# A new order of the sync engine's transfers and of Pool's list in a pipelined attention and expert kernel

## The edit

SP issues `xr` and then `xw` at the beginning of a step, then the second half (t = 1) of the global queries, the global maxima, and the second half of the global keys. The local keys' copies (`spread_local(1, ...)`) stand ahead of the wait for the local maxima. On Pool, the scatter of a window is moved from the second half of its step to the beginning of the next step, so that the residual addition of a window stands ahead of its scatter, and the fourth low part stands ahead of the token and of the addition into `x1`.

```diff
             def step(s, par):
                 a, b, c, d, f = stages(s)
                 ahead = back(s, -2)
-                if c:
-                    maxima_in(1, c, par)
-                if b:
-
-                    if d:
-                        wait_alone(sp, s2_full, nth(d, UNITS, UNITS - 1))
-                    spread_global(0, 1, b, 1 - par)
-                    spread_global(1, 1, b, 1 - par)
-                if a and (ahead[0] is not None or ahead[1] < NW):
-
-                    wait_alone(sp, xn_ready, nth(a, 1))
-                    sp.dma_start(xw[:, par, :, :], x_w[bass.ds(num(ahead), 1)].rearrange("w p q f -> (w p) q f")
-                                 ).then_inc(x_in[par], 16)
-                if f and num(s) < NW + 3:
-                    rows_out(f)
-                if a:
-
-                    if c:
-                        wait_alone(sp, s2_full, nth(c, UNITS, LU - 1))
-                    spread_local(0, a, par)
-                if b:
-                    maxima_in(0, b, 1 - par)
-                if a:
-                    spread_local(1, a, par)
                 if d:
 
                     if exists(back(d, 2)):
                         wait_alone(sp, x1_ready, nth(back(d, 2), 1))
                     sp.dma_start(xr[:, 1 - par, :, :], x_w[bass.ds(num(d), 1)].rearrange("w p q f -> (w p) q f")
                                  ).then_inc(xr_in[1 - par], 16)
+                if a and (ahead[0] is not None or ahead[1] < NW):
+
+                    wait_alone(sp, xn_ready, nth(a, 1))
+                    sp.dma_start(xw[:, par, :, :], x_w[bass.ds(num(ahead), 1)].rearrange("w p q f -> (w p) q f")
+                                 ).then_inc(x_in[par], 16)
+                if b:
+
+                    if d:
+                        wait_alone(sp, s2_full, nth(d, UNITS, UNITS - 1))
+                    spread_global(0, 1, b, 1 - par)
+                if c:
+                    maxima_in(1, c, par)
+                if b:
+                    spread_global(1, 1, b, 1 - par)
+                if f and num(s) < NW + 3:
+                    rows_out(f)
+                if a:
+
+                    if c:
+                        wait_alone(sp, s2_full, nth(c, UNITS, LU - 1))
+                    spread_local(0, a, par)
+                    spread_local(1, a, par)
+                if b:
+                    maxima_in(0, b, 1 - par)
                 if a:
...
                     if num(s) > LATE:
                         scatter(back(f), 1 - par)
                     inv_std_again(f, par)
+                    if num(s) <= LATE and exists(back(f)):
+                        scatter(back(f), 1 - par)
                 if f and num(s) < NW + 3:
                     residual(f, par)
...
-                if f and (num(s) < LATE or num(s) == NW + 3):
+                if num(s) == NW + 3:
                     scatter(f, par)
-                if num(s) == NW + 3:
                     residual(f, par)
+                if a:
+                    low_part(3, a)
                 if d:
                     token(d, par)
...
                     pool.tensor_tensor(x1[:, 1 - par, :, :], ybuf[:, :, :], xr[:, 1 - par, :, :], ALU.add).then_inc(x1_ready, 1)
-                if a:
-                    low_part(3, a)
```

More of the change, by code:

```diff
@@ L430, in step @@
                 ahead = back(s, -2)
-                if c:
-                    maxima_in(1, c, par)
+                if d:
+                    if exists(back(d, 2)):
+                        wait_alone(sp, x1_ready, nth(back(d, 2), 1))
+                    sp.dma_start(xr[:, 1 - par, :, :], x_w[bass.ds(num(d), 1)].rearrange("w p q f -> (w p) q f")
+                                 ).then_inc(xr_in[1 - par], 16)
+                if a and (ahead[0] is not None or ahead[1] < NW):
+                    wait_alone(sp, xn_ready, nth(a, 1))
+                    sp.dma_start(xw[:, par, :, :], x_w[bass.ds(num(ahead), 1)].rearrange("w p q f -> (w p) q f")
+                                 ).then_inc(x_in[par], 16)
                 if b:
```

## The program it belongs to

```python
x = L0_attn_x
x = x + _layernorm(attn(_layernorm(x)))          # two window attentions, fused
x = x + _layernorm(moe(_layernorm(x)))           # top-1 routing, 32 experts, capacity 1.25

lqs = x @ proj_local;  local_out  = _sliding_window_attn(lqs, Wl_in, ..., 128)
gqs = x @ proj_global; global_out = _sliding_window_attn(gqs, Wg_in, ..., 256)
fused = w[0] * local_out + w[1] * global_out
...
logits = xt @ w_router; top1 = argmax(softmax(logits)); accepted = pos < C
y = (silu(buf @ w_gate) * (buf @ w_up)) @ w_down
return xt + where(accepted, y[slot] * gate, 0)
```

## Where the time went without the edit

| What | Before |
|---|---|
| Median of three runs | 1492.41 us (1490.31 to 1495.82) |
| The profiled execution: its time, its span | 1489.71 us, 1487.8 us |
| TensorE busy | 1431.8 us (96%) |
| VectorE, ScalarE, Pool busy | 1215.1 us (82%), 875.5 us (59%), 722.7 us (49%) |
| SP's wait for maxima, 300 to 1000 us | 133.2 us in 39 waits |
| TensorE's waits, 140 to 1080 us | 4.0 us for ScalarE's `pt`, 1.8 us for `xn` |
| Pool's wait for the `xr` rows, 140 to 1080 us | 14.0 us in 12 waits, longest 6.2 |
| Pool's wait for ScalarE's `obuf`, 140 to 1080 us | 108.8 us in 26 waits |

### Its profile

The page is one execution under the profiler, slowest core; times in us unless marked ns, Lnnn a source line. Parts: engine busy times, 40 slices in busy tenths (PEclk is TensorE's granted clock), DMA queues, the critical chain, the costliest instruction groups (busy, mean ns, idle before and its releaser), DMA issues. The chain is left out here.

```text
span 1487.8 us, 38369 instructions
## 1 busy us (share of the span) xinstructions
PE 1431.8 (96%) x13021; PEld 1045.0 (70%) x13021; DVE 1215.1 (82%) x3509; ACT 875.5 (59%) x1907; POOL 722.7 (49%) x1133
## 2 busy tenths in 40 slices
PE   7889999999999999999999999999999888999996
PEld 4566777777777777777777777777777555777774
DVE  6677888888888888888888888888888873788887
ACT  3356767667767676676777767667776542222221
POOL 4113555444554445444445555455554432566666
PEclk9999999999999999999999999999999999999998
DMA  8997666666666766766666666676767413546441
GB/s 146 173 232 195 117 116 112 113 113 115 114 114 111 114 116 115 119 113 113 113 115 112 112 114 115 114 114 113 114 110 107 119 31 113 155 136 200 153 152 55
DMA packets 253411, 183.32 MB, mean 123 GB/s; under 512 B 29446, under 2 KB 251849, under 8 KB 253216
## 3 DMA queue, kind: packets, MB, share of 16 engines
q1 hardware_dynamic: 232976, 165.14, 58.7%
q10 hardware_dynamic: 13328, 12.00, 2.9%
q0 software_dynamic: 6912, 3.73, 1.3%
HBM read 55.78 MB, written 38.04 MB: 63 GB/s over the span
## 5 line engine op out<-in xcount | busy, mean ns | idle before, releaser
L1026 DVE TENSOR_REDUCE mx<-bank 128x2 f32<-128x512 f32 (+1 forms) x768 | 509.0, 671 | 123.3 <-PE bank L1508 100.2
L764 ACT ACTIVATE pt<-bank 128x512 f32<-128x512 f32 x768 | 436.7, 596 | 147.8 <-PE bank L1435 130.3
L1471 PE MATMUL bank<-xnT,weff 128*128 128x256 f32 x1024 | 247.4, 385 | 1.3 <-ACT xnT L856 0.8
L551 POOL TENSOR_TENSOR parts<-rest,parts 128x512 bf16<-128x512 f32 x128 | 149.3, 1166 | 193.0 <-ACT parts L781 193.0
L1471 PEld LDWEIGHTS bank<-xnT,weff 128*128 128x128 f32 x1024 | 186.9, 191 | 26.6 <-ACT xnT L856 1.0
L1511 PE MATMUL bank<-stack 96*128 96x256 bf16 x1024 | 197.0, 273 | 7.1 <-DVE mx L1026 6.9
L1433 PE MATMUL bank<-stack 128*128 128x256 bf16 x1024 | 195.8, 272 | 1.9 <-ACT pt L764 1.4
L1511 PEld LDWEIGHTS bank<-stack 96*128 96x128 bf16 x1024 | 85.5, 97 | 93.9 <-issue 48.3
L775 ACT ACTIVATE parts<-bank,bqk 128x256 bf16<-128x256 f32 x256 | 106.6, 468 | 66.4 <-PE bank L1471 64.0
L1662 PE MATMUL bank<-eT,ew 128*128 128x320 f32 x512 | 143.3, 433 | 0.8 <-ACT eT L898 0.8
L1435 PE MATMUL bank<-tri,identb 128*128 128x226 bf16 x512 | 133.2, 260 | 0.0
(11 more groups left out here) (169 smaller groups left out, 2722.9 us busy)
## 6 DMA issues: line engine op xcount, KB each, us to landing
stack<-parts SPq DMA_DIRECT2D x384, 128.0 KB, 4.7
stack<-parts SPq DMA_DIRECT2D x768, 64.0 KB, 2.9
slots_scratch<-zeros ACTq DMA_DIRECT2D x16, 650.0 KB, 5.4
xr<-x SPq DMA_DIRECT2D x32, 256.0 KB
out<-obuf SPq DMA_DIRECT2D x32, 256.0 KB, 3.3
ew<-w_gate SPq DMA_DIRECT2D x32, 256.0 KB, 4.2
ew<-w_up SPq DMA_DIRECT2D x32, 256.0 KB, 4.9
ew<-w_down SPq DMA_DIRECT2D x32, 256.0 KB, 4.4
```

What stands on the lines that cost most here:

```text
L551: pool.tensor_tensor(parts[:, j, 2, :], rest[:, j % 2, :], parts[:, j, 1, :], ALU.subtract).then_inc(lo_ready, 1)
L764: act.activation(pt[:, u % PTR, :], S2[u % 2][:, :], ACT.Exp).then_inc(p_ready, 1)
L1026: dve.reduce_max(dst, src, AX.X).then_inc(s1_read, 1)
L1471: last = pe.matmul(bank[:, t * WIN:(t + 1) * WIN], weff[:, b, c, qk * D + t * P:qk * D + (t + 1) * P], xnT[:, par, c, :], start=(c == 0), ...
```

## Expected

TensorE was taken to bound the steady state, idle 6.1 of 940 us; half of that, 3 us, was expected and nothing certain from filling, draining or expert stage: 1492.4 - 3 = 1489.4 us, range 1481 to 1498.

## Timing with the edit

The kernel needs nearly the same time, 0.38% less.

The kernel after takes 1486.78 us (median of 20 runs, 1484.20 to 1489.94); the kernel before, run beside it, takes 1492.55 us. The ratio is 0.9962 with a 95% interval of 0.9954 to 0.9971: 5.8 us faster, and the interval reaches from 4.3 to 6.9 us.

A forecast was written before the change was run, and what follows sets the result against it.

The forecast's parts named there:

- TensorE bounds the steady state: From 140 to 1080 us TensorE is idle only 6.1 of 940 us, so at most 6.1 us can be won there.
- the late rows reach TensorE through VectorE: Pool's add waited 14.0 us for xr; most should go, but it reaches TensorE only through VectorE's late maxima, part of 6.1 us.
- Of which I expect half, 3 us: Steady state, 140 to 1080 us: of at most 6.1 us to be won, half, 3 us, is expected.
- Nothing certain: Filling and draining of the pipeline: the change hardly touches them, so no certain gain was counted.
- SP's pause before the global maxima would stay: SyncE's long pause stays or becomes longer, since ScalarE makes these maxima in the same step; keys' transfers fill some.
- the scatter's move is off the path: Pool's scatter moves into the time in which Pool waits for ScalarE: work off the path, no gain counted.
- the expert stage gives nothing: Expert stage: the change hardly touches it, so nothing certain was counted from it.
- The way to a slower kernel: Global maxima land late, half a microsecond's wait in some 30 steps: 1507 us; chance of slower by over 0.5% 0.11.

## Afterwards

### Why the prediction's range held and its sum was half right

The prediction was 1489.4 us with a range of 1481 to 1498; 1486.78 us was measured. The main cause of the 5.8 us (1492.55 to 1486.78 us, ratio 0.9962) is the order of SP's transfers: the second reading of the input rows lands before its lateness reaches TensorE, and in the filling the local keys land before their scores. In five kernels with parts of the change in which the rows land sooner, 26 steady steps fell from 941.7 us to between 938.7 and 939.4 us, and the time to 0.9959 to 0.9979 of before. In the two in which they do not, Pool's new order alone (941.7 us, ratio 1.0000) and the local keys sooner alone (942.3 us, ratio 0.9988 with 1 in its interval), there is no certain gain.

**That TensorE bounds the steady state and leaves little to win: held.** It was idle 6.1 of 940 us, and the steady gain was 2.8 us.

**That the late rows reach TensorE through VectorE: held in its first link, and the rest of the way was another.** Pool waited 14.0 us for the rows and afterwards none. The prediction let VectorE's late maxima carry the delay. The trace shows VectorE's statistics of the sum waiting for Pool, then Pool's small chain, ScalarE's second normalisation and TensorE's transposes of it. In the kernel before, eight of the 26 steady steps take 36.3 to 36.8 us, and in each the first instructions of TensorE that are late are these transposes. The wait costs nothing until its slack is used up. Here are steps that follow one of 36.1 us, by how long after ScalarE's write of the step's global maxima Pool's addition starts ("pause filled": a later window's rows and half of the global queries are issued ahead of the global maxima):

| Addition starts, us | The step takes, us | Kernel |
|---|---|---|
| 28.1 | 36.1 | after, all 26 steps |
| 28.6 | 36.1 | pause filled, with Pool's new order |
| 29.0 | 36.5 | before |
| 29.1 | 36.6 | before; pause filled alone |
| 30.5 | 38.3 | local keys sooner alone |

From 140 to 1080 us TensorE waited 1.8 us for that normalisation before the change, and afterwards only for the softmax:

```profile
PE bank L1426 <- ACT pt L765: 4.2, 26, 0.2
```

**"Of which I expect half, 3 us": held, in part by luck.** By the copies of maxima 26 steps became 2.8 us shorter, and with nothing but these rows put first all of it was there (938.7 us). But the half was not worked out: of the 6.1 us idle 4.0 were waits for the softmax, which stayed (4.2 us).

**"Nothing certain" from the filling and the draining: failed; this is the mis-sized term.** One step of the filling took 36.3 us instead of 38.9: TensorE no longer stood 1.7 us at the start of the fifth step, where the last of the local keys had landed 0.1 us ahead of their scores, nor 0.8 us for the second normalisation, late by the same rows. The draining gave 0.5 us, which goes with Pool's order: the last steps take 87.7 to 87.8 us in three kernels with the new one and 88.1 to 88.2 in four with the old (two with a lower clock there, 89.4 and 89.7, aside). Together with the steady part that is 5.9 us by the two traces, against 5.8 us measured. That they agree so well is in part luck, for the traces also hold a loss ahead of the fifth step, of which a part seems to belong to the change; between runs of equal granted clock the gain is 4.0 to 5.3 us. With half of the global queries and a later window's rows ahead of the global maxima alone the fill step already took 36.2 us and the kernel 1488.24 us (0.9973). The error was to read the waits from 140 us on, where the kernel spends most of its time, and to leave the filling to one half sentence although TensorE's busy time was 33.31 of 35 us from 105 to 140 us.

**That SP's pause before the global maxima would stay, with the keys' transfers filling some of it: held in its first half.** From 300 to 1000 us SP waited 133.2 us for both kinds of maxima before and 132.3 after. What fills the pause is two reads and six copies of queries; the keys' copies stand behind the maxima. It was given no price, because TensorE had no wait for it in the steady state. But what stands behind it starts later, the local queries among it (11.0 us after the global maxima before, 5.5 after). The second reading of the rows stood behind a second pause, that for the local maxima.

**That the scatter's move is off the path: held, but for the draining.** Pool's new order alone took 1492.47 us (ratio 1.0000, 0.9990 to 1.0009), and Pool only waited longer for the rows, 33.6 us.

**That the expert stage gives nothing: held.** From the last write of maxima to the end it is 293.7 us before and 293.9 after.

**The way to a slower kernel, the global maxima landing behind 512 KB of rows and six key transfers (which are the queries'): did not occur in the steady state, and once in the filling.** In the steady state they were issued at 620.36 us after SP had waited for ScalarE, not for its own list, and TensorE shows no wait for them from 140 to 1080 us. At 80 us TensorE did wait 2.6 us for them, against 0.5 before.

What stays open: the gains of the parts overlap and do not add up (0.9979 for the rows first, 0.9973 for the pause, 0.9974 for both, 0.9959 for all but the pause). How the fill's part divides between the local keys and the pause is within the intervals. Why the local keys land so late in the filling no run tested; from 64 to 124 us ScalarE's queue also issues sixteen writes of 650 KB of zeros in the kernel before, and its DMA share is 0.94 from 105 to 140 us, against 0.63 to 0.69 in the steady state.

### What to carry to other kernels

In an engine's list in program order, a wait for something that is made late in the step belongs behind all that is ready at the step's start; what stands behind it starts only then, even what nobody has named as critical. A late transfer costs nothing until the slack of its reader is used up, so ask how late the reader may start. Look for the gain of a new order in three places, steady state, filling and draining, and measure the first by an instruction that stands at the same place in every step, since small gaps in TensorE's busy time don't add up to the whole. And several orders can cure the same lateness, so taking one part out of a change shows little until each part has been tried alone.

### What the runs showed of the hardware

Equal spans can hide a gain: the profiled executions of before and after both span 1487.8 us, though the medians differ by 5.8 us. In the first 105 us after had a granted clock of 0.85 and 0.90 in two stretches, before 0.90 and 1.00, and kernels with identical lists in the first three steps were up to 5.1 us apart at the same copy (109.4 to 114.5 us). Within the 20 runs of after alone the median is 1484.3 us where the mean granted clock was 0.995 and 1489.4 us where it was 0.992.

A TensorE gap can cost more than its length: with the second reading of the rows first alone, TensorE stood still for 3.7 us up to 143.5 us, the granted clock was 0.73 and 0.58 in the two stretches of 5 us from 140 us on (its levels are 1.2 and 2.4 GHz), and the step took 42.4 us where the whole change took 36.3: 2.4 us more than the gap.

What stands ahead of a transfer counts too: 256 KB of rows put first in the step landed in 2.8 to 3.7 us; behind six copies of 128 KB, issued at 604.55 us, their reader could start only at 610.8 us.
